# Storing one chunk as 120 rows and 8 rows in four of 32 tiles of a pairwise bilinear kernel

## What was changed

In tiles 4, 12, 20 and 28 the store of the `pool_sb` chunk is issued as two transfers, rows 0 to 119 and rows 120 to 127, each adding 16 to the semaphore. The waits on `pool_stored` count accordingly. Nothing else differs.

```diff
+    ROW_CUT = 120
+    CUT_TILES = range(4, 32, 8)
...
+        def pool_parts(t):
+            return [slice(0, ROW_CUT), slice(ROW_CUT, P)] if t in CUT_TILES else [slice(0, P)]
+
+        def pool_stored_before(t):
+
+            return 16 * sum(len(pool_parts(k)) for k in range(t % POOL_SLOTS, t, POOL_SLOTS))
...
                 sp.wait_ge(pooled, (tile + 1) * POOLED)
-                sp.dma_start(out_tiles[tile, :, pair_cols(*POOL_CHUNK)],
-                             pool_sb[tile % POOL_SLOTS][:]).then_inc(pool_stored[tile % POOL_SLOTS], 16)
+                for rows in pool_parts(tile):
+                    sp.dma_start(out_tiles[tile, rows, pair_cols(*POOL_CHUNK)],
+                                 pool_sb[tile % POOL_SLOTS][rows, :]).then_inc(pool_stored[tile % POOL_SLOTS], 16)
...
-            for n in range(POOL_SLOTS):
-                sp.wait_ge(pool_stored[n], 16 * ((TILES - 1 - n) // POOL_SLOTS + 1))
+            for t in range(TILES, TILES + POOL_SLOTS):
+                sp.wait_ge(pool_stored[t % POOL_SLOTS], pool_stored_before(t))
...
-                            act.wait_ge(pool_stored[tile % POOL_SLOTS], 16 * (tile // POOL_SLOTS))
+                            act.wait_ge(pool_stored[tile % POOL_SLOTS], pool_stored_before(tile))
```

## What the kernel has to compute

```python
# x: (4096, 24, 64) float32, W: (276, 64, 64) float32
i_idx, j_idx = pairs of combinations(range(24), 2)
xi = x[:, i_idx, :]
xj = x[:, j_idx, :]
return jnp.einsum('bpe,pef->bpf', xi, W) * xj      # (4096, 276, 64) float32
```

## Where the time went without the edit

| | before |
|---|---|
| time, median of 3 runs | 770.6 us (770.43 to 770.92) |
| time of the profiled execution | 770.59 us |
| its span | 768.5 us |
| TensorE busy | 630.3 us (82%) |
| VectorE busy | 581.0 us (76%) |
| GpSimd busy | 253.4 us (33%) |
| ScalarE busy | 174.3 us (23%) |
| moved by DMA | 319.89 MB, mean 416 GB/s |
| granted TensorE clock, mean | 0.923 |

### One profiled run, no edit

One profiled execution on the slowest core, in us unless ns is written; L12 is line 12 of the kernel. 1 busy time (PEld: TensorE's weight loads), 2 busy tenths in 40 slices (PEclk: granted clock), 3 DMA queues, 4 the chain that ended last, 5 costly groups with the idle time before them and its releaser, 6 DMA issues.

```text
span 768.5 us, 9248 instructions
## 1 busy us (share of the span) xinstructions
PE 630.3 (82%) x3392; PEld 398.1 (52%) x3392; DVE 581.0 (76%) x1152; ACT 174.3 (23%) x481; POOL 253.4 (33%) x358
## 2 busy tenths in 40 slices
PE   6999799888799696988788968699796889879750
PEld 3666466555465454665455545455554556546430
DVE  4999697768779586877778868689596887869760
ACT  2222222112222122221122212122121222212210
POOL 1444333224333233322333414243232333324330
PEclk9999999989989898999999989899898999989995
DMA  9999999999999999999999999999999999999992
GB/s 357 418 432 426 430 431 424 429 431 425 430 426 427 426 426 427 433 425 422 429 426 428 428 424 426 428 432 422 427 422 424 427 428 426 427 419 408 429 424 100
DMA packets 24957, 319.89 MB, mean 416 GB/s; under 512 B 2768, under 2 KB 2768, under 8 KB 8272
## 3 DMA queue, kind: packets, MB, share of 16 engines
q1 hardware_dynamic: 20736, 296.89, 91.1%
q10 hardware_dynamic: 4176, 22.42, 7.0%
HBM read 29.88 MB, written 289.41 MB: 415 GB/s over the span
## 4 chain that ended last, share of the span: by engine, by line
DMA 53%; PE 33%; POOL 6%; DVE 2%; ACT 1%; issue 1%; SPq 0%; POOLq 0%; ACTq 0%; DVEq 0%
DMA out_dram<-pool_sb 52%; PE unit L262 30%; POOL pool_sb L242 6%; PE unit L251 3%; DVE out_sb L337 2%; ACT pool_sb L218 1%; DMA x_sb<-x_dram 1%; SPq L161 0%; POOLq L103 0%; SPq L159 0%; ACTq L214 0%; DVEq L333 0%
## 5 line engine op out<-in xcount | busy, mean ns | idle before, releaser
L337 DVE TENSOR_TENSOR out_sb<-unit,x_sb 128x448 f32<-128x448 f32 (+3 forms) x1152 | 581.0, 579 | 160.8 <-PE unit L262 160.0
L262 PE MATMUL unit<-w_sb,xt_sb 64*128 64x448 f32 (+7 forms) x3008 | 573.3, 518 | 103.2 <-ACT pool_sb L218 102.9
L262 PEld LDWEIGHTS unit<-w_sb,xt_sb 64*128 64x128 f32 x3008 | 357.9, 199 | 262.8 <-ACT pool_sb L218 118.4
L242 POOL TENSOR_TENSOR pool_sb<-pool_sb,x_sb 128x256 f32<-128x256 f32 (+6 forms) x352 | 252.7, 741 | 490.2 <-ACT pool_sb L218 490.2
L218 ACT COPY pool_sb<-unit 128x256 f32<-128x256 f32 (+6 forms) x352 | 114.4, 385 | 444.4 <-PE unit L262 253.0
L194 ACT COPY xt_sb<-unit 128x384 f32<-128x384 f32 x128 | 61.5, 481 | 122.4 <-PE unit L251 122.4
L251 PEld LDWEIGHTS unit<-identity,x_sb 128*128 128x128 f32 x384 | 40.2, 142 | 80.0 <-DVE out_sb L337 67.0
L251 PE MATMUL unit<-identity,x_sb 128*128 128x128 f32 x384 | 70.2, 293 | 7.9 <-DMA x_sb<-x_dram 6.6
L194 ACT ACT_TABLE_LOAD x1 | 1.3, 1283 | 1.2 <-PEq L358 1.2
L229 POOL TENSOR_SCALAR_AFFINE_SELECT identity<-identity 128x128 f32<-128x128 f32 x1 | 0.3, 295 | 0.2 <-POOL identity L227 0.2
L227 POOL MEMSET identity<- 128x128 f32 x1 | 0.2, 205 | 0.3 <-POOLq L358 0.3
## 6 DMA issues: line engine op xcount, KB each, us to landing
out_dram<-out_sb SPq DMA_DIRECT2D x31, 2752.0 KB, 27.7
out_dram<-out_sb SPq DMA_DIRECT2D x31, 2400.0 KB, 26.6
out_dram<-out_sb SPq DMA_DIRECT2D x31, 2240.0 KB, 26.9
out_dram<-pool_sb SPq DMA_DIRECT2D x32, 1440.0 KB, 27.4
x_sb<-x_dram ACTq DMA_DIRECT2D x28, 768.0 KB, 12.4
x_sb<-x_dram SPq DMA_DIRECT2D x3, 768.0 KB, 14.1
out_dram<-out_sb SPq DMA_DIRECT2D x1, 1472.0 KB, 15.4
out_dram<-out_sb SPq DMA_DIRECT2D x1, 1440.0 KB, 13.6
```

The lines of the kernel that those rows point to most:

```text
L242: nc.gpsimd.tensor_tensor(here, here, x_sb[buf][:, xj:xj + jn * E], ALU.mult).then_inc(pooled, 1)
L262: done = nc.tensor.matmul(unit_ps[s][:, h, 0:jn * E], xt_sb[buf][rows, m, :], w_sb[rows, col:col + jn * E], start=True, stop=True)
L337: nc.vector.tensor_tensor(out_sb[g % OUT_SLOTS][:, o:o + jn * E], unit_ps[s][:, h, 0:jn * E], x_sb[buf][:, xj:xj + jn * E], ALU.mult).then ...
```

## A guess before measuring

The prediction took the DMA engines as the bound: 12.7 to 13.9 us off the last engine in the 768.5 us span, the second slowest ending about 757.7, plus 1 to 2 us receipt, gave span 758 to 760, time 760.5 us (757.5 to 766.5).

## Timing with the edit

New time over old: 1.026, so slower.

The changed kernel takes 791.4 us (median of 4 runs, 786.93 to 792.82) against 770.55 us before: a ratio of 1.026, with a 95% interval of 1.0233 to 1.0286. It is 20.9 us slower. The profiled execution of the changed kernel took 786.93 us, with a span of 784.9 us.

What follows compares the result with a forecast made beforehand.

Steps and rivals of the forecast that it cites:

- The bound: Steady stretch: all 16 DMA engines busy at 425 GB/s; at the end a single engine works, 12 to 14 us behind.
- The step that failed first: Four cut tiles: one engine spared 3.2 to 3.5 us each time; eight others gain four rows, 1.7 us each.
- the relieved engine: In each cut tile, the last engine, which gets none of the 120 rows and is spared 92 KB.
- The second step: At the kernel's end: if the engine that ends last is the one spared rows, it ends near 754 to 755 us.
- The strongest way to slower: At the end: the last engine gets an extra row per cut, adding 1.7 us: 772.3 us; chance of slower overall 0.09.
- The case in between: Between cuts: the lag is bounded by the slots and grows back, most gain goes, about 767 us remain; no chance given.
- The second issue on SyncE's queue: In each cut tile: two stores cost SyncE one more issue of 0.3 us, hidden by the 27.4 us backlog.
- The sum: Whole span: 12.7 to 13.9 us spared in four tiles, so the last engine ends near 754 to 755 us.
- The 1 to 2 us for the last receipt: At the kernel's end: 1 to 2 us added after the last engines finish, giving a span of about 758 to 760.

## Looking back

### Why the prediction was wrong

The main cause of the outcome: a chunk that is stored in two parts cut by rows makes the packets of the busy DMA engines take longer, its own and those of the whole stores that are under way with it. In 24 us after each cut the engines stay busy (share 0.99 to 1.01) but move 369 to 389 GB/s where they moved 411 to 429. The packets show why. Those that took over 1.5 times their usual time rose from 35 to 343, some took up to 4.3 times as long, and the added 207 engine-us over 16 engines are 12.9 of the 16.4 us by which the profiled span grew. Nearly half of it, 97 engine-us, fell on packets of stores that weren't cut; that engines hold each other up is the likely reading of this. With the 120-row store alone (the 8 rows left out) the kernel took 787.8 us, 17.5 us over its baseline of 770.3. With whole stores and only an 8-row store added it took 772.3 us. Cut into 112 and 16 rows it took 790.1 us. With the same tiles stored as two transfers of all 128 rows each, cut by columns, it took 770.5 us, no different from before.

Point by point:

- The bound. The prediction said that the DMA engines bound the kernel, at 425 GB/s with a share of 1.00, and that one engine ends some 12 to 14 us behind the rest. Both held: after the change a single engine still works from 778 us to 784 us, when most others were done by 770. The counts of engines held too: 15 for the 120-row store and eight for the 8-row store, by the 4-byte packets that close each engine's share (2796 packets under 512 bytes in place of 2768, and 2764 with the 120-row store alone).
- The step that failed first: "the relieved engine is spared 92 KB each time, 3.2 to 3.5 us", with "each of the eight others" paying 1.7 us, took every row to cost 0.43 us whichever engine moves it and whatever the others move. That didn't hold. The missing term, put at nothing, is that packets take longer, 12.9 us in the profiled execution. With the chunk cut in tile 4 alone, seven of ten runs took about 5 us longer than before (median 775.5 us).
- The second step: "If the straggler is the relieved engine". It isn't. With the cut in the last tile alone, the last engine's packets are eight rows and then one more, and the kernel took 772.3 us in place of the 767 us that relief would have given. By this step alone the kernel would have been slower, not faster. Whole stores with an extra 8-row store in four tiles fit it: four rows of 0.43 us are 1.7 us, and 2.0 us were measured, though the longer packets of that run would give about as much.
- The strongest way to slower was that the last engine is one of the eight with an extra row. It was priced at 772.3 us. The mechanism is there, and its 1.7 us are near the 2.0 us measured for the small stores, but it is a tenth of the loss.
- The case in between, that the lag grows back after each cut (about 767 us), played no part, since the lag of the last engine behind most of the others was never reduced (some 14 us after the change).
- The second issue on SyncE's queue was said to be hidden. It was, though it took longer than the 0.3 us forecast: the pair of issues took 1.6 to 2.1 us. Cut by columns the pairs took as long, and the time didn't move (770.5 us).
- The sum. 12.7 to 13.9 us off the span of 768.5 us are 754.6 to 755.8 us, not 754 to 755. The 1 to 2 us for the last receipt stood on no row of this case; in the trace of the kernel before the last row ends 0.9 us before the span does. Neither changes the sign of the forecast.

What was to be read beforehand: the forecast counted bytes for each engine and never asked which rows an engine reads. The Trainium skill ("DMA: Bandwidth & Descriptors", the descriptor swizzle) says that in a transfer to 128 partitions each engine writes one SBUF port of its own. The Trainium skill ("SBUF — State Buffer", the DMA port swizzle) puts eight partitions, in two groups of four that lie 32 apart, on each of 16 ports. If the same holds for reading, engines that take rows in another order meet on ports. The runs agree in what they can show: cutting rows costs with equal shares (112 and 16, 790.1 us), and cutting columns costs nothing (770.5 us).

What stays open: no run separates the reading side in SBUF from the writing side in DRAM, since a cut of the rows changes for both which engine takes which row, so the SBUF port is the likely path and isn't shown. The traces show how many engines a cut store uses and, after the cut at row 112, seven rows for each engine that could be followed, but not which rows. Nor was it found why one engine falls 12 to 14 us behind in the first place. The 3.5 us of the profiled execution beyond the longer packets are put down to engines that ran dry (share 0.87 from 720 to 744 us), by arithmetic on one trace.

### What to carry to other kernels

Where all DMA engines are busy, balance isn't bytes for each engine: keep every transfer on all 128 rows, and if a store has to be cut, cut its columns (no difference here), not its rows (about 5 us for each cut). A DMA share of 1.00 went with 369 GB/s as well as with 425 here; read the GB/s beside it, and where the two part, look at how long single packets take. Before work is taken off the engine that ends last, find out which one it is, with a change in the last tile alone, where nothing behind it blurs the answer.

### What the runs showed of the hardware

- Packets of busy DMA engines stretch a lot. With the rows of one chunk in four tiles cut, packets that usually take 432 to 818 ns took up to 4.3 times as long, and up to 6.0 times when cut into 112 and 16 rows. Nearly half of the added time (97 of 207 engine-us) fell on stores that weren't cut.
- A short disturbance lasts. A chunk worth about 3.5 us (1.47 MB at 425 GB/s) held the rate under 400 GB/s for 12 us after the first cut (132 to 144 us, lowest 313), and for some 24 us after the third (502 to 526 us). That engines reach the cut store at different times, and hold up other stores meanwhile, would explain it; this is argued.
- One engine ends 12 to 14 us behind most others in kernels whose stores give all engines the same number of rows. It is one of the eight that serve an 8-row store. The Trainium skill ("DMA: Bandwidth & Descriptors", why a DMA increments its semaphore by 16) says that a transfer over k engines, issued from queues like those used here, takes the lowest-numbered k. The Trainium skill ("DMA: Bandwidth & Descriptors", latency and other measured facts) says that engines 7 and 15 are usually the slower ones, and ties its best guess at the cause to transfers whose descriptors GpSimd writes; the stores here come from SyncE's queue. If both hold here, the last engine would be 7 and not 15. The trace shows that it serves the 8-row store, and no run shows its number.
- One cut in tile 4 gave two groups of times, 771.65 to 772.54 us (three runs) and 775.3 to 776.3 us (seven), where the kernel before, run beside it, stays within 770.0 to 771.3.
